# Order of VectorE's work at the end of self-attention: mask products of the last unit first, key pieces four to seven in one row behind them

## What was changed

The three mask products of the last self-attention unit (unit 7) are put ahead of all key pieces that were between them. Piece four stays ahead of the eviction of unit 7; pieces five, six and seven follow that eviction in one loop. No operation is added or removed, and nothing changes on another engine.

```diff
             evict(dve, SELF, 6)
 
+            for j in range(3):
+                diagonals(7, j)
             for i in range(4):
                 split_keys(4, i)
-            diagonals(7, 0)
-            for i in range(2):
-                split_keys(5, i)
-            diagonals(7, 1)
-            split_keys(5, 2)
-            diagonals(7, 2)
-            split_keys(5, 3)
-            for i in range(4):
-                split_keys(6, i)
             evict(dve, SELF, 7)
-            for i in range(4):
-                split_keys(7, i)
+            for p in range(5, PAIRS):
+                for i in range(4):
+                    split_keys(p, i)
             dve.wait_ge(sem("self_q_stored"), 48)
             dve.wait_ge(sem("v_ones"), 2)
             dve.wait_ge(sem("cross_v_ready"), len(CH))
```

## The computation

```python
def attn(q_in, kv_in, mask):                 # 16 heads of 8 columns
    q, k, v = heads(q_in @ Wq + bq), heads(kv_in @ Wk + bk), heads(kv_in @ Wv + bv)
    s = einsum('bhqd,bhkd->bhqk', q, k) / sqrt(8) + mask
    return merge(einsum('bhqk,bhkd->bhqd', softmax(s), v)) @ Wo + bo

x = layernorm(x + attn(x, x, causal))        # self-attention, 1024 x 1024
x = layernorm(x + attn(x, ctx, key_mask))    # cross-attention, 1024 x 6404
x = layernorm(x + moe(x) + shared_ffn(x))    # 8 experts of 176, top 2, and one of 352
```

## Baseline

| quantity | value |
|---|---|
| time, median of 3 runs | 933.02 us (930.99 to 934.38) |
| time of the profiled execution | 934.18 us |
| its span in the profile | 932.4 us |
| TensorE matmul busy | 853.3 us, 92% |
| ScalarE busy | 816.4 us, 88% |
| VectorE busy | 774.1 us, 83% |
| GpSimd busy | 89.4 us, 10% |
| exponential on ScalarE, 128x1024 | 1050 ns mean, 838 of them |
| eviction of one bank by VectorE (L380) | 687 ns mean |
| chain that ended last, by engine | TensorE 44%, ScalarE 26%, VectorE 16%, issue 10% |

### Its profile

One profiled execution on the slowest core, in us unless ns is written; L12 is line 12 of the kernel. 1 busy time (PEld: TensorE's weight loads), 2 busy tenths in 40 slices (PEclk: granted clock), 3 DMA queues, 4 the chain that ended last, 5 costly groups with the idle time before them and its releaser, 6 DMA issues.

```text
span 932.4 us, 15399 instructions
## 1 busy us (share of the span) xinstructions
PE 853.3 (92%) x5897; PEld 198.4 (21%) x5897; DVE 774.1 (83%) x1022; ACT 816.4 (88%) x906; POOL 89.4 (10%) x154
## 2 busy tenths in 40 slices
PE   6898889999999999999899989999999999999996
PEld 3622111112111111111112211111111111113442
DVE  6988767593899999999977599999989999963866
ACT  3688879999999999999999999999999999992322
POOL 4812030000000000000000000000000000000000
PEclk9989989999999999999999999999999999999999
DMA  7843242631312323232301112322333232403050
GB/s 256 125 115 98 54 121 75 221 131 55 92 64 65 104 63 106 73 102 68 107 20 57 57 59 89 90 82 82 93 86 92 77 99 66 155 2 96 0 125 22
DMA packets 25963, 82.57 MB, mean 89 GB/s; under 512 B 7656, under 2 KB 12120, under 8 KB 23788
## 3 DMA queue, kind: packets, MB, share of 16 engines
q0 software_dynamic: 10512, 45.23, 17.2%
q1 hardware_dynamic: 14366, 32.89, 12.7%
q10 hardware_dynamic: 1008, 3.41, 1.0%
HBM read 68.36 MB, written 11.38 MB: 86 GB/s over the span
## 4 chain that ended last, share of the span: by engine, by line
PE 44%; ACT 26%; DVE 16%; issue 10%; DMA 2%; POOL 1%; SPq 0%; ACTq 0%; DVEq 0%; POOLq 0%
ACT ring L343 25%; PE ps L315 18%; PE ps L286 15%; PE ps L1195 5%; DVE lane L359 2%; PE ps L1209 2%; DVE region_q L350 2%; DMA region_q<-sscr_self 1%; DVE bound_queries L359 1%; DVE ring L370 1%; DVE lane L357 1%; POOL region_q L552 1%; PE ps L435 1%; DVE region_q L354 1%; DVE region_q L353 1%
## 5 line engine op out<-in xcount | busy, mean ns | idle before, releaser
L343 ACT ACTIVATE ring<-ps 128x1024 f32<-128x1024 f32 (+1 forms) x838 | 771.7, 1050 | 24.0 <-PE ps L286 22.6
L315 PE MATMUL ps<-ring,vx_cross 128*9 128x512 f32 x3032 | 397.9, 597 | 0.6 <-ACT ring L343 0.5
L286 PE MATMUL ps<-region_q,region_k 52*128 52x512 bf16 x1632 | 291.5, 386 | 44.0 <-ACT ring L343 14.9
L286 PEld LDWEIGHTS ps<-region_q,region_k 52*128 52x128 bf16 x1632 | 69.7, 93 | 465.9 <-ACT ring L343 416.4
L359 DVE SCALAR_TENSOR_TENSOR lane<-lane,region_q 128x1024 f32<-128x1024 f32 x117 | 143.3, 1225 | 4.0
L350 DVE TENSOR_SCALAR region_q<-ps 128x1024 int32<-128x1024 f32 x58 | 70.9, 1222 | 38.5 <-PE ps L286 38.4
L359 DVE SCALAR_TENSOR_TENSOR bound_queries<-bound_queries,region_q 128x1024 f32<-128x1024 f32 x57 | 69.8, 1225 | 2.0
L1290 ACT ACTIVATE ring<-ps 128x512 f32<-128x512 f32 (+1 forms) x28 | 16.7, 597 | 61.8 <-PE ps L1195 61.7
L315 PEld LDWEIGHTS ps<-ring,vx_cross 128*9 128x9 f32 x3032 | 45.2, 88 | 105.9 <-issue 81.0
L1195 PE MATMUL ps<-xT,region_m 128*128 128x512 f32 (+1 forms) x112 | 54.3, 611 | 2.1 <-issue 2.1
L315 PE MATMUL ps<-ring,vx_self 128*9 128x512 f32 (+3 forms) x384 | 42.2, 528 | 10.0 <-DVE ring L370 6.3
(11 more groups left out here) (204 smaller groups left out, 534.1 us busy)
## 6 DMA issues: line engine op xcount, KB each, us to landing
kst_self<-in_mask POOLq DMA_DIRECT2D x32, 400.5 KB, 4.6
yn<-in_mask POOLq DMA_DIRECT2D x24, 400.5 KB, 4.7
region_k<-kscr_cross SPq DMA_DIRECT2D x30, 306.0 KB
region_k<-kscr_cross SPq DMA_DIRECT2D x30, 204.0 KB
kscr_cross<-region_k POOLq DMA_DIRECT2D x24, 204.0 KB, 3.3
kTscr<-region_m POOLq DMA_DIRECT2D x1, 3264.0 KB, 12.1
region_m<-in_mask POOLq DMA_DIRECT2D x1, 3202.0 KB, 19.3
yn<-in_mask POOLq DMA_DIRECT2D x8, 398.5 KB, 4.3
```

What stands on the lines that cost most here:

```text
L286: last = pe.matmul(ps[:, 2 * (k % SLOTS) + a, at:at + m], key_stack(n, step.unit, step.pair, rows, kt), qs[rows, step.pair, q0:q0 + m], st ...
L315: ins = pe.matmul(ps[row:row + VW, pl.banks[step.unit], q0 - step.x * BANK:BANK], held, weights, start=kt == 0 if pl.causal else k == firs ...
L343: act.activation(out, banks, ACT.Exp).then_inc(sem(n + "_exped"), 1)
```

## Timing with the edit

The kernel now needs 0.71% more time.

The kernel after the change took 939.70 us (median of 9 runs, 936.50 to 942.03), the kernel before 932.56 us in its 9 (930.99 to 935.13). The ratio is 1.0071, with a 95% interval of 1.0052 to 1.0089: the change made the kernel slower by 0.7%, about 7 us.

What follows compares the result with a forecast made beforehand. The prediction took the late key load, which TensorE needs at step 25, as the bound. It summed 933.0 + 5.1 (step 25 later) + 0.7 (lower clock) = 938.8 us, range 936.5 to 940.9.

Steps and rivals of the forecast that it cites:

- Which wait binds: Late key load, landing about 147.1 us, binds TensorE's key read at 147.68, with about 0.6 us of slack.
- VectorE idles instead of splitting: Around the last self-attention masks, VectorE idles waiting for ScalarE; all four pieces follow the third mask, ending near 123.4 us.
- The store behind a piece: Pieces six and seven wait for stores of pieces four and five; a buffer frees about 4.8 us after its split.
- When piece seven ends: Last key split on VectorE ends at 138.7 us instead of 133.08, 5.6 us later.
- the third mask starting 0.75 us earlier: Last self-attention unit: third mask can start about 0.75 us before its 122.89, cross-attention starting about that much earlier.
- From piece seven to step 25: Late load lands at about 152.7 us instead of 147.1; cross-attention step 25 is scored about 5.1 us later.
- The prediction's rival: Stores and late load run faster, hiding the delay; masks' 0.75 us stays: 932.3 us. Chances: faster 0.03, within 0.3% 0.07.
- VectorE late on step 12 hides in the stall: In cross-attention, VectorE starts step 12 about 2 us late, hidden inside the stall for the late load.
- The clock behind the stall: A stall at the late load may lower the clock, as behind the mask gaps (0.59); adds an estimated 0.7 us.

## Afterwards

### Why the prediction was right, and which steps were mis-sized

The main cause of the slower time is the late key load of the first cross-attention unit: the transfer that brings back the keys from the 25th tile on. It can start only when the last of eight key pieces is split and stored, and TensorE needs it at step 25. Before the change step 25 was scored 0.6 us after the load had landed. With the change the last piece ends 6.5 us later, counted from the last work ahead of the changed part; the load starts 8.1 us and lands 7.4 us later, step 25 is scored 6.8 us later, and VectorE's first operation on the next unit comes 7.8 us later. The proof is a kernel in which VectorE works in its old order and only that load is held back: it took 939.87 us, against 939.70 with the change and 932.56 before it.

Point by point:

- **Which wait binds.** The prediction passed over the mask waits and took the transfer, from a slack of 0.6 us in the trace. That was right: 7.40 us of lateness less that slack is 6.8, and step 25 came 6.84 us later. With the load issued early in the old order, from other stored keys, the kernel took 933.18 us, a ratio of 1.0004, and step 25 kept its place, so the load costs nothing until it is late.
- **VectorE idles instead of splitting.** Right. Before the masks it waited 8.9 us in three waits (7.45, 0.71, 0.71) for ScalarE, and all four pieces came behind them. With piece four alone put back ahead of the masks the kernel took 937.06 us. The Trainium skill says the same of the queue, in the page "PSUM — Partial Sum Buffer", section "Engine vs sequencer instructions": the queues of ScalarE, VectorE and GpSimdE are strict FIFO. The trace agrees: with a mask at the head of the queue no split moved up into the 7.45 us.
- **The store behind a piece.** The prediction took 4.8 us from the end of a split until its buffer is free. For key pieces four and five it was 4.99 and 4.89 us (129.25 to 134.24, 133.21 to 138.10). The Trainium skill, in the page "DMA: Bandwidth & Descriptors", section "Anatomy of one DMA — SWDGE (gpsimd) path", puts about 2 us of fixed cost on each transfer, most of it completion. The trace agrees with a floor of that size: in the kernel before, transfers between these buffers took 2.2 us at the least and 3.3 us in the median from issue to landing.
- **When piece seven ends: mis-sized.** Forecast 5.6 us later, measured 6.5. The step that missed is the third mask starting 0.75 us earlier. In the profiled run it came 10.95 us after VectorE's eviction of self-attention unit 6, against 10.93 before, because ScalarE's last six exponentials of self-attention began 6.17 us after it instead of 5.40. TensorE's granted clock in the 4 us behind that eviction was 0.50, against 0.64. That is no work of the change: the old order with only the load held back also had 0.50 there, and 6.16 us. Compared at like clocks the new order has the third mask 0.78 us earlier (10.15 against 10.93, exponentials at 5.4 us in both) or 0.74 us earlier (10.95 against 11.69, at 6.2 us in both). So the gain of 0.75 us exists, and the clock took it back in this execution.
- **From piece seven to step 25: mis-sized.** The load was assumed to begin 5.3 us behind the piece's end, as before; it began 6.9 us behind (141.45 to 148.37), with 5.05 us of waiting for the last store instead of 3.44. It then took 8.0 us instead of 8.7. The prediction's rival, that stores and load run faster and hide the delay, held for the load by 0.7 us and not for the last store. Together that is 15.0 us instead of 14.0. The late end of the last store is no accident of one execution: with the new order and the load issued early, SyncE's next transfer, which waits for the same store, followed piece seven by 6.0 us, and by 6.3 in the changed kernel; it was 4.7 or 4.8 in the four traces with the old order or with piece four back ahead of the masks. What makes it in the new order stays open.
- **VectorE late on step 12 hides in the stall.** Right, though it was 2.8 us late (27.98 against 25.20 us behind that eviction) where the prediction had about 2. With the load out of the way the new order took 935.65 us, so this lateness by itself costs about 2.5 us against the old order with the same early load. It doesn't add to the load's: the load held back in the old order, without this lateness, is as slow as the change.
- **The clock behind the stall.** Forecast 0.7 us. From step 25 to VectorE's first operation on the next unit it was 25.18 us before and 26.16 with the change: 0.98 us. It was 1.11 us with the load held back in the old order and 0.97 with piece four back ahead of the masks, so about 1 us each time. That the clock is its cause fits the granted clock of 0.50 to 0.59 next to each stall, but no run tested it apart.

The sum forecast 5.8 us of loss; 7.1 us were measured as a difference of medians, 6.6 by the ratio, and 7.8 between the two profiled executions. The terms that were too small against those 7.8 us are the lateness of piece seven (0.9 us), the time from its end until the load lands (0.9 us) and the clock (0.3 us). The forecast of 938.8 us came within 0.9 us of the 939.70 partly by luck: it started from 933.0, and the kernel before took 932.56 in its nine runs.

### What to carry to other kernels

Work of an in-order queue that sits between two waits is often free filling, even where it seems to delay the thing that waits. Before moving it behind the waits, follow it to its last consumer and read the slack there: here 0.6 us at a transfer some 25 us further on, for a gain of 0.8 us at the masks. Lateness of several kinds that ends at one wait counts as the largest, not as the sum, so test each alone.

### What the runs showed of the hardware that was not expected

- A stall of TensorE in this stretch cost about 1 us more than its length. With waits of 4.85, 7.17 and 4.34 us ahead of step 25 the granted clock was between 0.50 and 0.59 in the 4 us windows next to the stall, the lower of its two levels (1.2 of 2.4 GHz) for most or all of them, and the first eight value matmuls behind the stall took 1.90 us instead of 1.05. The extra was 0.98, 1.11 and 0.97 us, much the same for the stall of 7.17 us as for the shorter ones.
- The clock also differs between executions in the same place, where TensorE's and ScalarE's work is the same: 0.50 or 0.51 in three traces and 0.64 to 0.69 in the three others, in the 4 us behind the eviction of self-attention unit 6, with ScalarE's last exponentials of self-attention 0.8 us apart (at 6.2 and at 5.4 us behind it). One profile of each kernel would have hidden the earlier mask; comparing runs with equal clocks showed it.
- The same three stores of a key piece let the late load begin 5.3 us after the piece was split before the change, 5.4 with piece four back ahead of the masks, and 6.9 with the change. In the last case the DMA engines moved nothing more after about 145.8 us, yet the wait for the store ended near 147.8; before the change nothing more moved after about 137.4, and the wait ended at 137.8. The granted clock of TensorE was 0.50 from 144.8 to 147.8 us in the changed kernel and also near the end of the last store in the other trace where it came late, and 1.00 there in the four where it did not. A low clock alone does not do it: before the change the store of piece five freed its buffer at 129.79 us, less than 1 us behind its last bytes, with the clock at 0.50. The cause was not tested and stays open.
